# Attention weights of four units per batch element turned by device memory, fetched by ScalarE

### What is the reference?

```python
h = layernorm(x) * (1 + ca) + sa
qkv = h @ c_attn_w + c_attn_b
Q, K, V = split(qkv, 3)
Q_cam, K_cam, V_cam = Q[:, :, :128], K[:, :, :128], V[:, :, :128]
base_A = softmax(Q_cam @ K_cam.T * SCALE)                  # first softmax
cam_ctx = base_A @ V_cam
cam_bias = tanh(cam_ctx * cam_gate) @ K_cam.T * (SCALE * layer_weight)
final_attn = softmax(Q @ K.T * SCALE + cam_bias)           # second softmax
x = x + ga * ((final_attn @ V) @ c_proj_w + c_proj_b)
h = layernorm(x) * (1 + cb) + sb
x = x + gb * (gelu(h @ proj1.T + proj1_bias) @ proj2.T + proj2_bias)
```

### What does the change do?

Unit 5 of each first softmax joins the units that go through device memory. ScalarE instead of SyncE issues the read of those units, in step u + 2. Their block transpose goes from SBUF to a new array in SBUF (`pt_raw`) in one instruction instead of to PSUM in two, and the copy and the subtraction are one instruction each as well. VectorE does the transpose right behind the row maximum of step u + 3. The second context moves from step 7 to step 8.

```diff
+CTX_AT = (5, 8, 9, 11)
 Q = P // 32
 DMA_UNITS = range(T, UNITS - 2)
 DMA_NORMS = ((0, 3), (1, 0), (1, 1), (1, 3))
 TOGETHER = ((T, T + 1), (T + 2, T + 3), (T + 4,), (T + 5,))
-DMA_CAM = ((2, 4, 6), (2, 4, 6))
-TRIPS = ([("p", 0, u) for u in (*DMA_CAM[0], *DMA_UNITS)] + [("h", 0, 3), ("h", 1, 0), ("h", 1, 1)]
-         + [("p", 1, u) for u in (*DMA_CAM[1], *DMA_UNITS)] + [("h", 1, 3)])
+DMA_CAM = (2, 4, 5, 6)
+TRIPS = ([("p", 0, u) for u in (*DMA_CAM, *DMA_UNITS)] + [("h", 0, 3), ("h", 1, 0), ("h", 1, 1)]
+         + [("p", 1, u) for u in (*DMA_CAM, *DMA_UNITS)] + [("h", 1, 3)])
...
+            pt_raw = sb("pt_raw", [P, 2, T, 2 * P], scope=raw_pt)
...
-            late = {5 + 2 * p: [("ctx", p)] for p in range(T // 2)}
+            late = {s: [("ctx", p)] for p, s in enumerate(CTX_AT)}
...
-                return 2 if t[0] == "p" and t[2] < T else t[2] % 2
+                return 2 - DMA_CAM.index(t[2]) % 2 if t[0] == "p" and t[2] < T else t[2] % 2
...
+        def landing_free(eng, trip):
+
+            before = slot(trip)[1]
+            if before is None:
+                return
+            kind, b, n = before
+            if kind == "h":
+                wait(eng, ht_psum, b, 2 * n + 2)
+            elif n < T:
+                wait(eng, camt_ready, b, cam_by(n))
+            else:
+                wait(eng, t_psum, b, psum_by(n))
+
+        def read_rows(eng, queue, trip):
+
+            d, _ = back(*trip)
+            eng.wait_ge(*sent(*trip))
+            queue.dma_start(landing(d), turned[TRIPS.index(trip), :, :, :, :].rearrange("q c i n -> (q c) (i n)"))\
+                .then_inc(probs_back[d], 16)
...
+            def cam_fetch(b, u):
+
+                landing_free(act, ("p", b, u))
+                if b == 0 and u == DMA_CAM[0]:
+                    wait(act, ht_psum, 0, 4)
+                read_rows(act, nc.scalar, ("p", b, u))
+
+            def cam_high(b, u):
+
+                wait(act, camt_ready, b, cam_by(u))
+                A(unit_of(pt_hi, u), unit_of(pt_raw, u), ACT.Copy).then_inc(camhi_ready, 1)
...
                 for s in range(UNITS + 2):
+                    if s - 2 in DMA_CAM:
+                        cam_fetch(b, s - 2)
                     if s - 2 in DMA_UNITS and s < UNITS - 1:
                         softmax_exp(b, s)
-                    if s >= 2 and not (s - 2 < T and by_dma(b, s - 2)):
+                    if s >= 2 and s - 2 not in DMA_CAM:
                         prob_high(b, s - 2)
                     if s < 2 and b + s:
                         v_high(b, 3 + s)
@@ -779,12 +811,14 @@
                         for kind, k in fillers(b, s):
                             if kind == "v" and s >= 2:
                                 v_high(b, k)
+                    if s - 3 in DMA_CAM:
+                        cam_high(b, s - 3)
+                    if s < UNITS:
+                        for kind, k in fillers(b, s):
                             if kind == "qk":
                                 qk_copies(b, k)
                             if kind == "ctx":
                                 cam_tanh(b, k)
-                    if s - 3 < T and by_dma(b, s - 3):
-                        prob_high(b, s - 3)
                 affine(b, 4)
                 affine(b, 5)
                 for n in range(HC):
@@ -943,9 +977,24 @@
...
+            def cam_turn(b, u):
+
+                d, count = back("p", b, u)
+                dve.wait_ge(probs_back[d], count)
+                if u >= 4:
+                    wait(dve, ctx_psum, b, (u - 4) // 2 + 1)
+                V.transpose(unit_of(pt_raw, u).rearrange("p t (i c) -> p i t c", i=Q),
+                            landing(d).rearrange("p (i t r) -> p i t r", i=Q, t=T)).then_inc(camt_ready, 1)
+
+            def cam_low(b, u):
+
+                wait(dve, camhi_ready, b, cam_by(u))
+                V.tensor_tensor(unit_of(pt_lo, u), unit_of(pt_raw, u), f(unit_of(pt_hi, u)), ALU.subtract)\
+                    .then_inc(camlo_ready, 1)
+
...
                 for s in range(UNITS + 2):
                     if s < UNITS - 1:
                         row_max(b, s)
+                    if s - 3 in DMA_CAM:
+                        cam_turn(b, s - 3)
                     if b == 0 and s == 0:
                         qk_low(0, 3)
                     if s < 2 and b + s:
@@ -1079,13 +1130,14 @@
                         for kind, k in fillers(b, s):
                             if kind == "v" and s >= 2:
                                 v_low(b, k)
+                    if s - 3 in DMA_CAM:
+                        cam_low(b, s - 3)
+                    if s < UNITS:
+                        for kind, k in fillers(b, s):
                             if kind == "qk":
                                 qk_low(b, k)
                             if kind == "mod":
                                 mod_columns_second()
-                    if s - 3 < T and by_dma(b, s - 3):
...
                     wait(pe, vlo_ready, b, T)
-                wait(pe, ptlo_ready, b, 4 * p + 4)
+                for u in (2 * p, 2 * p + 1):
+                    if u in DMA_CAM:
+                        wait(pe, camlo_ready, b, cam_by(u))
+                    else:
+                        wait(pe, ptlo_ready, b, turned_by(u))
                 a_free(b, "ctx", p)
                 for t in range(T):
                     last = mm3(a_bank(b, "ctx", p)[:, 0:2 * P], v_hi[:, t, 0:DK], v_lo[:, t, 0:DK],
@@ -1375,7 +1431,7 @@
```

More of the change, by code:

```diff
@@ L41, in adaln_block_kernel @@
     ctx = ExitStack()
-    raw, raw_w1, raw_w2 = ExitStack(), ExitStack(), ExitStack()
+    raw, raw_w1, raw_w2, raw_pt = ExitStack(), ExitStack(), ExitStack(), ExitStack()
     with ctx:
@@ L110, in adaln_block_kernel @@
             wmod2_raw = sb("wmod2_raw", [P, EC, 4 * E], scope=raw)
-        pt_hi, pt_lo = (sb(f"pt_{n}", [P, 2, T, 2 * P], F32R) for n in ("hi", "lo"))
+        pt_hi = sb("pt_hi", [P, 2, T, 2 * P], F32R)
+        with raw_pt:
+            pt_raw = sb("pt_raw", [P, 2, T, 2 * P], scope=raw_pt)
+        pt_lo = sb("pt_lo", [P, 2, T, 2 * P], F32R)
         gt_hi, gt_lo = (a[:, :, :, :].rearrange("p a t n -> p (a t n)")
@@ L176, in adaln_block_kernel @@
         pnorm_ready = lsem("pnorm_ready", T)
-        t_psum = lsem("t_psum", 2 * UNITS - 2)
+        t_psum = lsem("t_psum", 2 * (UNITS - len(DMA_CAM)) - 2)
         apart_psum = lsem("apart_psum", 2)
-        pthi_ready = lsem("pthi_ready", 2 * UNITS)
-        ptlo_ready = lsem("ptlo_ready", 2 * UNITS)
+        pthi_ready = lsem("pthi_ready", 2 * (UNITS - len(DMA_CAM)))
+        ptlo_ready = lsem("ptlo_ready", 2 * (UNITS - len(DMA_CAM)))
+        camt_ready = lsem("camt_ready", len(DMA_CAM))
+        camhi_ready = lsem("camhi_ready", len(DMA_CAM))
+        camlo_ready = lsem("camlo_ready", len(DMA_CAM))
         ctx_psum = lsem("ctx_psum", T // 2)
@@ L199, in adaln_block_kernel @@
         y_out = sem("y_out")
-        probs_out = [sem(f"probs_out{d}") for d in range(2)]
+        probs_out = [sem(f"probs_out{d}") for d in range(3)]
         probs_back = [sem(f"probs_back{d}") for d in range(3)]
@@ L246, in adaln_block_kernel, with turned_by, psum_by, cam_by @@
                       "wvp": wv_lo_ready, "gate": gate_copied, "row": row_added}
[L248 to L261, removed]
+        IN_BANKS = [u for u in range(UNITS) if u not in DMA_CAM]
+        def turned_by(u, g=1):
+            return 2 * IN_BANKS.index(u) + g + 1
+        def psum_by(u, g=1):
+            return 2 * [v for v in IN_BANKS if v != APART].index(u) + g + 1
+        def cam_by(u):
+            return DMA_CAM.index(u) + 1
+        def unit_of(a, u):
+            return a[:, (u // 2) % 2, :, (u % 2) * P:(u % 2 + 1) * P]
         T_JOBS = []
@@ L267, in adaln_block_kernel @@
                 T_JOBS += [(0, "mod", 1)]
-            T_JOBS += [(b, "p", 2 * u + g) for u in turn_order(b) if u != APART for g in range(2)] + [(b, "h", r) for r in range(4, 8)]
+            T_JOBS += [(b, "p", 2 * u + g) for u in IN_BANKS if u != APART for g in range(2)] + [(b, "h", r) for r in range(4, 8)]
         T_READ_OUT = {"p": ptlo_ready}
@@ L295, in read_out @@
                 s = qklo_ready
-            return s, b * per.get(s, 0) + (turned_by(b, k // 2, k % 2) if kind == "p" else k + 1)
+            return s, b * per.get(s, 0) + (turned_by(k // 2, k % 2) if kind == "p" else k + 1)
         def v_bank(b, t):
@@ L312, in sent @@
             n = TRIPS.index(trip)
-            return probs_out[n % 2], 16 * Q * (n // 2 + 1)
+            return probs_out[n % 3], 16 * Q * (n // 3 + 1)
         def back(*trip):
@@ L397, in write_rows @@
                     sp.dma_start(turned[k, :, :, i, :].rearrange("q c n -> c q n"),
[L398 to L405, removed]
+                                 rows[32 * i:32 * (i + 1), :].rearrange("p (q n) -> p q n", q=Q)).then_inc(probs_out[k % 3], 16)
             def send_probs(b, u):
@@ L412, in fetch_probs @@
             def fetch_probs(b, u):
```

(28 more changed lines are left out.)

### What does the profiler show before the change?

One profiled execution on the slowest core, in us unless ns is written; L12 is line 12 of the kernel. 1 busy time (PEld: TensorE's weight loads), 2 busy tenths in 40 slices (PEclk: granted clock), 3 DMA queues, 4 the chain that ended last, 5 costly groups with the idle time before them and its releaser, 6 DMA issues.

```text
span 296.8 us, 4825 instructions
## 1 busy us (share of the span) xinstructions
PE 291.6 (98%) x1720; PEld 258.6 (87%) x1720; DVE 220.3 (74%) x431; ACT 161.6 (54%) x272; POOL 142.7 (48%) x185
## 2 busy tenths in 40 slices
PE   8999999999999999999999999999999999999995
PEld 7898988999988998888888888889998999888885
DVE  4796768787689989778975687697768995946632
ACT  2665766763443448616933686656443445924920
POOL 3435837497776548049033141564263145325523
PEclk9999999999999999999999999999999999999999
DMA  6991163358654000461231023346676200041002
GB/s 210 376 375 33 33 181 103 110 161 255 171 196 141 2 1 2 128 192 35 73 107 35 3 70 116 99 135 157 205 222 188 88 0 4 21 122 53 18 0 73
DMA packets 23864, 33.36 MB, mean 112 GB/s; under 512 B 2464, under 2 KB 19616, under 8 KB 23840
## 3 DMA queue, kind: packets, MB, share of 16 engines
q1 hardware_dynamic: 23840, 33.05, 36.7%
HBM read 18.89 MB, written 13.63 MB: 110 GB/s over the span
## 4 chain that ended last, share of the span: by engine, by line
PE 66%; DVE 14%; ACT 6%; DMA 5%; issue 4%; POOL 2%; SPq 2%; DVEq 0%; ACTq 0%; POOLq 0%
PE a_ps L1411 9%; PE s_ps L210 8%; PE s_ps L212 7%; PE s_ps L211 7%; PE a_ps L210 7%; PE a_ps L212 7%; PE a_ps L211 6%; DVE nmax L956 5%; DMA f32s<-turned 4%; PE a_ps L1410 4%; ACT prob L713 4%; DVE pt_lo L950 3%; DVE t_ps L934 2%; SPq L397 2%; PE s_ps L1188 2%
## 5 line engine op out<-in xcount | busy, mean ns | idle before, releaser
L713 ACT ACTIVATE prob<-s_ps,nmax 128x1024 f32<-128x1024 f32 x32 | 35.7, 1117 | 48.8 <-DVE nmax L956 46.9
L956 DVE TENSOR_REDUCE nmax<-s_ps 128x1 f32<-128x1024 f32 x32 | 38.9, 1215 | 5.9 <-PE s_ps L212 5.9
L698 ACT ACTIVATE pt_hi<-t_ps 128x512 fp32r<-128x512 f32 x60 | 33.8, 598 | 16.3 <-DVE t_ps L934 10.1
L1411 PE MATMUL a_ps<-w_two,pt_hi 128*128 128x512 f32 x120 | 41.7, 396 | 0.0
L950 DVE TENSOR_TENSOR pt_lo<-t_ps,pt_hi 128x512 fp32r<-128x512 f32 x60 | 38.5, 683 | 2.6 <-ACT pt_hi L698 2.0
L210 PE MATMUL s_ps<-k_hi,q_hi 128*128 128x512 f32 x96 | 37.8, 394 | 0.0
L212 PE MATMUL s_ps<-k_hi,q_lo 128*128 128x512 f32 x96 | 37.5, 391 | 0.0
L211 PE MATMUL s_ps<-k_lo,q_hi 128*128 128x512 f32 x96 | 37.5, 391 | 0.0
L210 PE MATMUL a_ps<-v_hi,pt_hi 128*128 128x256 f32 x128 | 36.4, 285 | 0.6 <-DVE pt_lo L950 0.5
L212 PE MATMUL a_ps<-v_hi,pt_lo 128*128 128x256 f32 x128 | 35.8, 280 | 0.0
L211 PE MATMUL a_ps<-v_lo,pt_hi 128*128 128x256 f32 x128 | 35.7, 279 | 0.0
(11 more groups left out here) (179 smaller groups left out, 750.6 us busy)
## 6 DMA issues: line engine op xcount, KB each, us to landing
turned<-prob SPq DMA_DIRECT2D x72, 128.0 KB, 2.4
f32s<-turned SPq DMA_DIRECT2D x16, 512.0 KB, 3.7
xn<-turned SPq DMA_DIRECT2D x6, 512.0 KB, 3.2
w_raw<-w_t SPq DMA_DIRECT2D x2, 1024.0 KB, 12.2
turned<-xn SPq DMA_DIRECT2D x16, 128.0 KB, 2.4
out<-x_all SPq DMA_DIRECT2D x16, 128.0 KB, 1.7
x_all<-x SPq DMA_DIRECT2D x3, 512.0 KB, 9.5
wmod_raw<-wmod SPq DMA_DIRECT2D x1, 1024.0 KB, 8.9
```

Source lines behind the costliest of these rows:

```text
L698: A(pt_hi[:, (u // 2) % 2, 4 * g:4 * g + 4, (u % 2) * P:(u % 2 + 1) * P], p_bank(b, u, g)[:, :].rearrange("p (t n) -> p t n", n=P), ACT.Co ...
L713: A(dst, src, ACT.Exp, bias=nmax[:, u:u + 1], accum_out=rsum[:, u:u + 1]).then_inc(exp_ready, 1)
L956: V.tensor_reduce(nmax[:, u:u + 1], s_ps[u % 2][:, :], AX.X, ALU.max, negate=True).then_inc(nmax_ready, 1)
L1411: last = M(o[:, :].rearrange("p (v n) -> p v n", v=2), gt_hi[:, c, n], w2_two[:, :, c, :], start=c == 0, stop=c == HC - 1)
```

### How fast was the old version?

| | us |
|---|---|
| median of 3 runs | 299.5 (298.27 to 300.06) |
| the profiled execution | 298.67, its span 296.8 |
| TensorE busy | 291.6 (98%) |
| VectorE busy | 220.3 (74%) |
| ScalarE busy | 161.6 (54%) |
| GpSimd busy | 142.7 (48%) |
| waits of TensorE by the view of waits | 1.2 and 0.5 |

### What was predicted before the run?

TensorE was taken to bound the kernel, busy 291.6 of 296.8 us. Per batch element -0.9 + 1.6 + 0.8 = +1.5 us, twice +3.0, gave 302.5, taken as 302.0 us since part of the first gap may vanish; range 297.7 to 304.5.

### Faster or slower?

Slower: a run takes 0.57% more time than it did.

The changed kernel took 300.86 us (median of 7 runs, 300.47 to 301.71), the kernel before 299.38 us (298.27 to 300.06). The ratio is 1.0057 with a 95% interval of 1.0038 to 1.0077: the change costs 1.7 us by this ratio and 1.5 us by the two medians. The profiled execution has a span of 298.7 us (before: 296.8).

The account below looks back on a forecast made before the run.

Parts of the forecast that it names:

- The work that leaves TensorE: Unit 5's eight transposes leave TensorE in each batch element: about 0.9 us with the refill, 1.8 us in all.
- The first gap: Between the scores of units 7 and 8: TensorE waits about 1.6 us for k_lo, ending near 54.1.
- The second gap: At context 2: unit 5's low part by VectorE at 63.7 or later, TensorE there at about 62.9; about 0.8 us more.
- The sum: Each batch element: -0.9 + 1.6 + 0.8 = +1.5 us; twice, +3.0, so 302.5, taken as 302.0 us.
- twice, +3.0: Whole kernel: the +1.5 us of each batch element counted for both, giving 302.5 us.
- The way to the other side: Maxima ahead of turns bring k_lo early enough for no TensorE gaps: 297.7 us; chance of faster by over 0.5% 0.22.

### Why was the prediction right in its direction and too large in its sum?

**Main cause.** Unit 5's way through device memory and VectorE. It takes 0.8 us of transposes off TensorE in each batch element and makes TensorE wait for longer than that. With unit 5 alone given back to TensorE the ratio to the kernel before fell from 1.0057 (1.0038 to 1.0077) to 1.0012 (0.9988 to 1.0037), and the median from 300.86 to 299.50 us. With the second context in step 7, where it was before, unit 5's way makes the difference between 0.9961 and 1.0075, about 3.4 us: its low part is ready only 2.0 and 3.0 us after TensorE wants it for the third context. A part of that is a lower granted clock (0.989 to 0.994) in four of the seven runs with unit 5 in device memory; the three at 0.999 or more average 301.14 us, the ten of the other kernel 298.15 us, 3.0 us apart. The later context hides most of that wait but costs 0.5% of its own: with unit 5 on TensorE, moving the context to step 8 took the ratio from 0.9961 to 1.0012. Both steps together outweigh what the rest of the change wins (0.9961 alone).

**The work that leaves TensorE.** The prediction took 0.9 us per batch element; the start of one transpose group to that of the next work was 0.79 us. TensorE's busy time fell by 1.6 us against the 1.8 that were forecast.

**The first gap.** The prediction said that with transposes and context (3.7 us of work, not the 3.5 that it gives) gone from between them, the scores of unit 8 would wait 1.6 us behind those of unit 7. The trace has waits of 1.63 and 1.51 us. The size was right, and in part by luck, since the releaser was another: the prediction named the chain maximum, exponential, k_hi, k_lo and put its end at 54.1; it ended at 53.62. What ended last was GpSimd's update of q, at 53.99. It was late because the division of unit 5 ahead of it took 2.54 instead of 1.13 us, while VectorE did two subtractions from SBUF. With the first of them moved two steps later the division took 1.13 us, and the gap fell to 1.2 us and ended with k_lo: that is what the predicted chain alone was worth. The time stayed (ratio 1.0062). The Trainium skill, "SBUF — State Buffer", section "SBUF: two separate sides", states that a VectorE instruction with two SBUF inputs and a GpSimd instruction that reads SBUF want the same port pair, and that the one that starts first keeps it for the whole instruction; the trace agrees: the subtraction had started at 47.87 us, the division at 48.05, and it took 2.54 us against 1.13. Before the change unit 2's subtraction read PSUM.

**The second gap.** The prediction put 0.8 us ahead of the third context, for unit 5's low part at 63.7 or later, from two VectorE steps of 4.9 us. The steps took 4.9 and 4.7 us and the low part was done at 63.21, just in time: in the first batch element TensorE lost nothing ahead of that context, and 0.55 us behind it, at the scores of unit 10. In the second it lost 0.4 us ahead and 0.5 us behind. At unit 10 it waited for q, whose update was late because the tanh stood behind unit 5's copy on ScalarE and a multiplication on GpSimd took 1.05 instead of 0.47 us beside unit 5's subtraction; with unit 5 back on TensorE and the context left in step 8 this wait was gone. So the sum of 0.6 and 0.9 us is near the 0.8 that were forecast, but more than half of it came by a chain that the prediction did not have, and that the size held is luck. The part of ScalarE in the low part's chain was not in the prediction either: it stands in its order before a read until the writes have landed, which held exponential 7 up by 1.0 us in one profile of the second batch element and by nothing in another. With the context in step 7 and these reads given back to SyncE the ratio fell from 1.0075 to 1.0019 (the intervals overlap slightly), and the wait in the second batch element from 3.0 to 1.6 us.

**The sum.** Forecast were +1.5 us for each batch element; the stretch from the scores of unit 7 to those of unit 10 grew by 1.55 and 1.81 us. The step that failed is "twice, +3.0", for it lets all of that reach the end and counts the rest of the change as nothing. Measured were 1.5 us by the medians, 1.7 by the ratio and 1.9 by the spans. The rest of the change by itself, with unit 5 on TensorE and the context in step 7, has the ratio 0.9961 (0.9938 to 0.9984), about 1.2 us less than the kernel before. Against that kernel the two steps cost 0.0096 in the ratio, some 2.9 us, close to the 3.0 of the sum. The traces show where the 3.4 us of the stretches became 1.9: 0.2 us lie ahead of the scores of unit 7 in the first batch element; 0.65 us came back behind the scores of unit 10, most of it a wait of 0.5 us for a low part at 85.39 us of the kernel before that the changed one does not have; 0.3 us in the feed-forward part of the first, and 0.35 us behind the scores of unit 10 in the second. The wait at 85 us stands in all profiled kernels with unit 5 on TensorE (0.5, 0.4 and 0.4 us) and in none of the others, so it goes with unit 5's new way; why was not tried. The last two pieces are there in about the same size with both steps put back too (0.25 and 0.45 us), so they go with the rest of the change, or with the one profile of the kernel before. What in the rest wins the 1.2 us stays open.

**The way to the other side.** It was that earlier maxima would bring k_lo early enough for no gap at all. Maximum 6 did start 1.55 us earlier, but TensorE came 3.9 us earlier to the scores that need k_lo (52.35 instead of 56.24).

### What carries over to other kernels?

Work taken off a bound engine may have been the cover of another chain: before it is moved, read what the next instruction of that engine waits for and when that is ready. Here 0.8 us of transposes and 2.9 us of context stood ahead of scores that otherwise wait 1.3 us for k and 1.6 us for q, so taking the 0.8 us away and the context later won nothing. An operand moved from PSUM to SBUF can make a VectorE instruction stand in GpSimd's way, and a DMA issued from a busy engine's queue puts its wait into that engine's order; both should be looked for in the timeline of the engine that was not changed. And when several things change at once, the ones expected to cost nothing need a run of their own: here they were worth 1.2 us.

### What was not expected of the hardware?

VectorE and GpSimd hold each other up both ways, and a waiting division was not let in between two subtractions: the division of 1.12 us, begun at 48.05, ended at 50.59, so 1.4 us of its 2.54 were waiting, through one subtraction and the next. That is not a fixed order: with the first subtraction split in halves the division got in ahead of the last one, waited for 0.9 us, and the last subtraction took 1.51 instead of 0.69 us. In the other direction the subtraction at 57.02 took 1.49 us instead of 1.20 while a division ran until 57.45. The block transpose from SBUF to SBUF, with one input, was not disturbed: 1.24 us at 54.66 beside a division until 55.09 that took its 1.12 us. The Trainium skill, "SBUF — State Buffer", section "Who interferes with whom", states that a VectorE instruction with at most one SBUF input, outside its two-port modes, does not contend, and this agrees.

In the profile of the kernel with the context in step 7 and SyncE's reads (302.13 us, the longest of its ten runs), TensorE's granted clock fell behind the wait of 2.0 us. Its windows of 2 us (PE busy, PEld, DVE, ACT, POOL, granted clock, DMA share, GB/s):

```profile
62.00:64.00 2.00, 0.29 (x3) 0.05 (x1) 1.41 (x1) 1.54 (x3) 1.92 (x3) 1.00 0.81 268
64.00:66.00 2.00, 1.74 (x10) 1.77 (x11) 2.00 (x3) 0.68 (x1) 1.92 (x2) 0.67 0.53 156
66.00:68.00 2.00, 2.00 (x11) 2.00 (x11) 2.00 (x5) 1.53 (x3) 1.29 (x1) 0.50 0.29 67
68.00:70.00 2.00, 2.00 (x13) 1.79 (x12) 0.80 (x1) 0.56 (x1) 0.44 (x1) 0.97 0.71 181
```

0.50 is the lower of the two levels, 1.2 GHz. The third context took 4.43 us there instead of 2.81 in the kernel that differs from it only by ScalarE's reads, whose wait of 2.0 us at the same place left the clock at 1.00, as its wait of 3.05 us in the second batch element did. The clocks of all runs fit: of the 27 runs of the three kernels with unit 5 in device memory and the context in step 7, whose waits ahead of the third context are 1.6 to 3.05 us, 13 have a mean granted clock of 0.989 to 0.994, and in each kernel they average 1.3 to 1.8 us more than the others; of the 37 runs of the changed kernel and the other three, whose longest waits are 1.2 to 1.6 us, none is below 0.998. Of the kernel before it is 4 of the 48 runs beside the experiments. So a gap can cost more than its own length, and not in every execution.
